# Transposed one-hots from broadcast destination rows instead of TensorE transposes, in a graph attention kernel

**Trace summary.** How to read it: one execution, slowest core, us unless ns; L and a number is a source line. 1 busy time by engine, 2 the same in 40 slices (tenths; PEclk the granted TensorE clock), 3 DMA queues, 4 the chain that set the end, 5 groups by cost and what they waited for, 6 DMA issues and landing times. The chain is left out here.

```text
span 1878.3 us, 41647 instructions
## 1 busy us (share of the span) xinstructions
PE 1548.3 (82%) x9493; PEld 1252.8 (67%) x9494; DVE 1241.8 (66%) x3355; ACT 610.4 (32%) x2088; POOL 1076.6 (57%) x1206
## 2 busy tenths in 40 slices
PE   1999956887979797888979788888786995599996
PEld 0788835775868676677767676767665885366664
DVE  5566645776768676766867676767565997655553
ACT  0111133443434343344444343344332331022221
POOL 3000007777777777777767676767645884444442
PEclk9999977999989898989989898999896555699998
DMA  5344407777777777878778676878666997433331
GB/s 147 114 129 133 135 34 211 215 216 223 221 222 221 222 228 224 230 207 228 225 217 227 193 220 186 227 209 228 190 150 188 274 276 252 145 126 122 120 118 46
DMA packets 129151, 352.14 MB, mean 187 GB/s; under 512 B 21729, under 2 KB 25827, under 8 KB 128445
## 3 DMA queue, kind: packets, MB, share of 16 engines
q0 software_dynamic: 76608, 252.16, 47.9%
q1 hardware_dynamic: 52124, 94.87, 15.6%
HBM read 295.15 MB, written 54.47 MB: 186 GB/s over the span
## 5 line engine op out<-in xcount | busy, mean ns | idle before, releaser
L625 POOL DMA_INDIRECT msg_rows<-node_table,msg_index x840 | 797.3, 949 | 239.7 <-issue 227.1
L805 PE MATMUL msg_ps_sum<-msg_message,msg_hot 128*128 128x260 f32 x3328 | 839.0, 406 | 77.8 <-issue 56.7
L805 PEld LDWEIGHTS msg_ps_sum<-msg_message,msg_hot 128*128 128x128 f32 x3328 | 645.5, 200 | 204.2 <-issue 106.0
L665 DVE TENSOR_TENSOR msg_message<-msg_rows,msg_ps_chain 128x2048 f32<-128x2048 f32 x208 | 473.8, 2278 | 2.2 <-issue 2.0
L664 DVE TENSOR_SCALAR msg_message<-msg_ps_chain 128x32 f32<-128x32 f32 x208 | 39.9, 192 | 258.4 <-PE msg_ps_sum L805 225.2
L266 PE MATMUL nod_ps_v<-proj,nod_xT 128*128 128x264 f32 x784 | 183.7, 388 | 0.0
L706 ACT COPY msg_hotT<-msg_ps_chain 128x512 bf16<-128x512 bf16 x212 | 124.0, 585 | 152.1 <-PE msg_ps_chain L781 123.1
L713 ACT COPY msg_stage<-logit 128x48 bf16 x848 | 161.4, 232 | 21.5 <-issue 7.8
L647 DVE TENSOR_SCALAR msg_hot<-msg_lane,step_dst 128x128 bf16<-128x128 bf16 x856 | 163.8, 268 | 2.6 <-issue 2.5
L266 PEld LDWEIGHTS nod_ps_v<-proj,nod_xT 128*128 128x128 f32 x784 | 146.2, 191 | 22.8
L790 PEld LDWEIGHTS msg_ps_chain<-msg_stage,msg_hotT 128*128 128x128 bf16 x2544 | 92.0, 96 | 85.0 <-ACT msg_hotT L706 48.3
(11 more groups left out here) (184 smaller groups left out, 1537.7 us busy)
## 6 DMA issues: line engine op xcount, KB each, us to landing
msg_rows<-node_table,msg_index POOLq DMA_INDIRECT x840, 4.2
node_table<-nod_row SPq DMA_DIRECT2D x49, 260.0 KB, 2.1
sums<-msg_out SPq DMA_DIRECT2D x49, 260.0 KB
upd_agg<-sums SPq DMA_DIRECT2D x49, 260.0 KB, 3.6
x_rows<-upd_row SPq DMA_DIRECT2D x49, 257.0 KB, 4.0
nod_xt<-in_x SPq DMA_DIRECT2D x48, 256.0 KB, 2.7
upd_xt<-in_x SPq DMA_DIRECT2D x48, 256.0 KB, 4.5
w<-in_L_ffn_W SPq DMA_DIRECT2D x16, 512.0 KB, 10.4
```

The lines of the kernel that those rows point to most:

```text
L625: pool.indirect_dma_start(out=rows[:, r, j], out_offset=None, in_=table, in_offset=bass.IndirectOffsetOnAxis(ap=index[:, r, j:j + 1], axis ...
L665: dve.tensor_tensor(message[:, b, :, 0:D].rearrange("p g (h f) -> p g h f", h=H), rows[:, q, :, 0:D].rearrange("p g (h f) -> p g h f", h=H ...
L805: ins = pe.matmul(ps_sum[:, half * BANK:][:, bass.ds(at, SUM // 2)], hot[:, q, j], message[:, q % 2, j, half * (SUM // 2):(half + 1) * (SU ...
```

**Starting point.**

| | before |
|---|---|
| median of 3 runs | 1880.2 us (1876.04 to 1881.46) |
| the profiled execution | 1880.1 us, span 1878.3 us |
| busy over the span: PE, DVE, ACT, POOL | 1548.3, 1241.8, 610.4, 1076.6 us |
| DMA | 352.14 MB in 129151 packets, mean 187 GB/s |
| mean granted TensorE clock | 0.891 |
| first and last gather of the message phase | 280.08 us, and between 1380 and 1390 us |
| DMA share from 390 to 700 us, from 700 to 1000 us | 0.79, 0.78 |

**Reference program.**

```python
feat_src = (feat @ W_src + b_src).reshape(N, HEADS, OUT_FEATS)   # feat = layernorm(x)
feat_dst = (feat @ W_dst + b_dst).reshape(N, HEADS, OUT_FEATS)
feat_v = (feat @ W_val + b_val).reshape(N, HEADS, OUT_FEATS)
el = einsum('nhf,hf->nh', feat_src, attn_l)
er = einsum('nhf,hf->nh', feat_dst, attn_r)
e = el[src] + er[dst]
e = where(e >= 0, e, 0.2 * e)
exp_e = exp(e - segment_max(e, dst)[dst])
a = exp_e / maximum(segment_sum(exp_e, dst)[dst], 1e-16)
rst = segment_sum(feat_v[src] * a[:, :, None], dst)
```

**Change tried.** In `shift_phase`, the destinations of every step, relative to their block, are also copied as bf16 and stored to DRAM as one long row (`dst_rows`). In `message_phase`, a DMA issued by ScalarE broadcasts the 2,048 destinations of four groups to all 128 partitions (two buffers), and VectorE compares them with the partition's own number, which gives the transposed one-hots of a group in one instruction. The transposes and the copies out of PSUM go. The plain one-hots are compared in f32 at once, so that the widening copies go too. `hotT` has four buffers where it had two.

```diff
 def shift_phase(nc, c, t, table, dst_rows):
+        dst16 = sb("dst16", [P, SCH, P], BF16)
+            sp.wait_ge(dst16_ready, 1)
+            sp.dma_start(dst_rows.rearrange("(c p e) -> p c e", p=P, e=P), dst16[:, :, :]).then_inc(dst16_out, 16)
+            sp.wait_ge(dst16_out, 16)
...
+            act.wait_ge(rows_ready, 2 * SCH)
+            act.copy(dst16[:, :, :], step_rows[:, 1]).then_inc(dst16_ready, 1)
...
 def message_phase(nc, c, table, dst_rows, sums):
-        hot16 = sb("hot16", [P, Q, G, P], BF16)
+        dst_wide = sb("dst_wide", [P, 2, WG, G * P], BF16)
         hot = sb("hot", [P, Q, G, P])
-        hotT = sb("hotT", [P, 2, G, P], BF16)
+        hotT = sb("hotT", [P, S, G, P], BF16)
...
         # VectorE
+            def turned_hots(g, q, turn):
+                dve.wait_ge(dst_in[q // WG % 2], 16 * (turn + 1))
+                dve.tensor_scalar(hotT[:, q % S].rearrange("p g n -> p (g n)"), dst_wide[:, q // WG % 2, q % WG],
+                                  c.part[:, 0:1], None, ALU.is_equal).then_inc(hotT_ready, 1)
             def hots(g, q):
                 wait(dve, summed, g - Q + 1)
                 for j in range(G):
-                    ins = dve.tensor_scalar(hot16[:, q, j], lane16[:, :], c.step_dst[:, bass.ds(g * G + j, 1)], None, ALU.is_equal)
+                    ins = dve.tensor_scalar(hot[:, q, j], c.lane[:, :], c.step_dst[:, bass.ds(g * G + j, 1)], None, ALU.is_equal)
                 ins.then_inc(hot_ready, 1)
...
                     messages(g, q % Q, q % 2)
                     logits(g + 2, (q + 2) % Q, U // Q * k + (q + 2) // Q)
+                    turned_hots(g + 6, (q + 6) % Q, U // Q * k + (q + 6) // Q)
                     hots(g + 6, (q + 6) % Q)
...
         # ScalarE
-            def widen(g, q):
-                act.wait_ge(hot_ready, g + 1)
-                wait(act, summed, g - Q + 1)
-                act.copy(hot[:, q], hot16[:, q]).then_inc(widened, 1)
-            def copy_turned(g, b, n):
-                act.wait_ge(hot_turned, g + 1)
-                wait(act, er_ready, g - 1)
-                act.copy(hotT[:, b], ps_hot[n]).then_inc(hot_copied, 1)
+            def load_dst(w, s, made):
+                wait(act, hotT_ready, made)
+                act.dma_start(dst_wide[:, s].rearrange("p a n -> p (a n)"),
+                              dst_rows[bass.ds(w * (WORD * P), WORD * P)].rearrange("(o n) -> o n", o=1).broadcast_to([P, WORD * P])
+                              ).then_inc(dst_in[s], 16)
...
+                    if q % WG == 0:
+                        load_dst(U // WG * k + q // WG + 2, q // WG % 2, g + WG)
                     exp(g + 2, (q + 2) % S)
-                    widen(g + 5, (q + 5) % Q)
                     indices(g + Q, q % Q, U // 2 * k + (q + Q) // 2)
                     evacuate(act.snap(words[0]), q % WG)
-                    copy_turned(g + S, q % 2, q % S)
                     stage_blocks(g + S, q % 2, act.snap(words[1]), q % WG)
...
         # TensorE
-            def turn(g, q, b):
-                pe.wait_ge(hot_ready, g + 1)
-                wait(pe, messages_ready, g - S + 1)
-                for j in range(G):
-                    ins = pe.transpose(ps_hot[b][:, j], hot16[:, q, j], ident16[:, :])
-                ins.then_inc(hot_turned, 1)
             def spread(g, b, e):
-                pe.wait_ge(hot_copied, g + 1)
+                pe.wait_ge(hotT_ready, g + 1)
                 pe.wait_ge(staged, g + 1)
                 for j in range(G):
                     for part in range(3):
-                        ins = pe.matmul(ps_er[e][:, j], hotT[:, b, j], stage[:, b, j, part], start=part == 0, stop=part == 2)
+                        ins = pe.matmul(ps_er[e][:, j], hotT[:, e, j], stage[:, b, j, part], start=part == 0, stop=part == 2)
...
-                    turn(g + S, (q + S) % Q, q % S)
                     accumulate(g, q)
```

More of the change, by code:

```diff
@@ L405, in _, with shift_phase @@
                       start=True, stop=True).then_inc(brow_done, 1)
-def shift_phase(nc, c, t, table):
+def shift_phase(nc, c, t, table, dst_rows):
     thirds = ((0, 3), (3, 3), (6, 2))
@@ L436, in shift_phase @@
         rows_ready, turned, kept = sem("rows_ready"), sem("turned"), sem("kept")
+        dst16_ready, dst16_out = sem("dst16_ready"), sem("dst16_out")
         top_ready, top_all, flag_ready, ordered = sem("top_ready"), sem("top_all"), sem("flag_ready"), sem("ordered")
@@ L440, in shift_phase, with _ @@
         block = ctx.enter_context(nc.Block())
+        @block.sync
+        def _(sp):
+            sp.wait_ge(dst16_ready, 1)
+            sp.dma_start(dst_rows.rearrange("(c p e) -> p c e", p=P, e=P), dst16[:, :, :]).then_inc(dst16_out, 16)
+            sp.wait_ge(dst16_out, 16)
         def is_wide(eng):
@@ L563, in _, with message_phase @@
                     link(dve.tensor_tensor(rests, rests, parts[:, :, part], ALU.subtract))
-def message_phase(nc, c, table, sums):
+def message_phase(nc, c, table, dst_rows, sums):
     with ExitStack() as ctx:
@@ L572, in message_phase @@
         rows = sb("rows", [P, Q, G, ROW])
-        lane16 = sb("lane16", [P, P], BF16)
-        ident16 = sb("ident16", [P, P], BF16)
-        hot16 = sb("hot16", [P, Q, G, P], BF16)
+        dst_wide = sb("dst_wide", [P, 2, WG, G * P], BF16)
         hot = sb("hot", [P, Q, G, P])
         stage = sb("stage", [P, 2, G, 3, 2 * H], BF16)
-        hotT = sb("hotT", [P, 2, G, P], BF16)
+        hotT = sb("hotT", [P, S, G, P], BF16)
         z = sb("z", [P, S, G, H])
@@ L584, in message_phase @@
         chain = [ps(f"chain{i}", [P, BANK]) for i in range(S)]
-        ps_hot = [b[:, 0:G * P // 2].bitcast(BF16).rearrange("p (g n) -> p g n", g=G) for b in chain]
-        ps_er = [b[:, G * P // 2:G * P // 2 + G * 2 * H].rearrange("p (g n) -> p g n", g=G) for b in chain]
-        weight = [b[:, G * P // 2 + G * 2 * H:G * P // 2 + G * 3 * H].rearrange("p (g h) -> p g h", g=G) for b in chain]
+        ps_er = [b[:, 0:G * 2 * H].rearrange("p (g n) -> p g n", g=G) for b in chain]
+        weight = [b[:, G * 2 * H:G * 3 * H].rearrange("p (g h) -> p g h", g=G) for b in chain]
         ps_sum = ps("sum", [P, 4 * BANK])
         indexed, gathered = sem("indexed"), [sem(f"gathered{q}") for q in range(Q)]
-        hot_ready, hot_turned, hot_copied = sem("hot_ready"), sem("hot_turned"), sem("hot_copied")
+        dst_in, hotT_ready = [sem(f"dst_in{i}") for i in range(2)], sem("hotT_ready")
         er_ready, logits_ready, weights_ready = sem("er_ready"), sem("logits_ready"), sem("weights_ready")
         messages_ready, summed = sem("messages_ready"), sem("summed")
-        widened, staged = sem("widened"), sem("staged")
+        hot_ready, staged = sem("hot_ready"), sem("staged")
         block_done, block_read, out_free = sem("block_done"), sem("block_read"), sem("out_free")
@@ L639, in _ @@
             link = Chain(dve, ordered)
-            dve.tensor_copy(ident16[:, :], c.ident[:, :])
-            link(dve.tensor_copy(lane16[:, :], c.lane[:, :]))
+            def turned_hots(g, q, turn):
+                dve.wait_ge(dst_in[q // WG % 2], 16 * (turn + 1))
+                dve.tensor_scalar(hotT[:, q % S].rearrange("p g n -> p (g n)"), dst_wide[:, q // WG % 2, q % WG],
+                                  c.part[:, 0:1], None, ALU.is_equal).then_inc(hotT_ready, 1)
             def hots(g, q):
@@ L667, in messages @@
                                   weight[q % S].unsqueeze(3).broadcast_to([P, G, H, HD]), ALU.mult).then_inc(messages_ready, 1)
+            for g in range(4):
+                turned_hots(g, g, 0)
             for g in range(6):
@@ L672, in _ @@
             logits(1, 1, 0)
+            for g in range(4, 6):
+                turned_hots(g, g, 0)
             def one_pass(k):
@@ L741, in evacuate @@
                     pass
+            for w in range(2):
+                load_dst(w, w, 0)
             for g in range(Q):
@@ L750, in _ @@
             for g in range(S):
-                widen(g, g)
-                copy_turned(g, g % 2, g)
                 stage_blocks(g, g % 2, act.snap(words[0]), g)
-            widen(S, S)
             exp(0, 0)
@@ L773, in _ @@
             looped(act, None, 1, NPASS, one_pass)
+            for s in range(2):
+                act.wait_ge(dst_in[s], 16 * (NWORD // 2 + 1))
         @block.tensor
         def _(pe):
-            def turn(g, q, b):
-                pe.wait_ge(hot_ready, g + 1)
-                wait(pe, messages_ready, g - S + 1)
-                for j in range(G):
-                    ins = pe.transpose(ps_hot[b][:, j], hot16[:, q, j], ident16[:, :])
-                ins.then_inc(hot_turned, 1)
             def spread(g, b, e):
-                pe.wait_ge(hot_copied, g + 1)
+                pe.wait_ge(hotT_ready, g + 1)
                 pe.wait_ge(staged, g + 1)
@@ L820, in inputs @@
                 def inputs():
-                    pe.wait_ge(widened, g + 1)
+                    pe.wait_ge(hot_ready, g + 1)
```

(6 more changed lines are left out.)

**Effect.** Change in run time: -2.6%.

The kernel after the change took 1829.2 us (median of 4 runs, 1822.2 to 1833.3), the kernel before 1878.1 us beside it: a ratio of 0.9736, with a 95% interval from 0.9697 to 0.9774. That is 49 us less.

The account below looks back on a forecast made before the run. GpSimd's gathers were taken as the floor, about 1,830 us, with TensorE and VectorE setting the other 50 us. From 1,880 us, 20 come back and 2 are added: 1,862 us, range 1,835 to 1,892.

Parts of the forecast that it names:

- The floor: Message phase: GpSimd's gather issue, 105 pairs at 10.05 us, at least 1,055 us, limits any gain to about 1,830 us.
- The failed step: GpSimd's waits for index copies in the message phase: of 50.9 us, 20 expected back, stalls at block and loop ends staying.
- The transposes were booked: TensorE in the message phase: loses the transposes, 84.9 us busy with 63.0 us idle before them.
- two copies fewer per group: ScalarE in the message phase: losing these copies also shortens the way from a block's end back to TensorE; no separate size.
- The new compare: VectorE, one 128x512 compare per group: at most 0.37 us each, 77 us in 208 groups.
- The f32 one-hots: VectorE's plain one-hots, 268 ns each in bf16: comparing in f32 may add 10 to 30 us.
- VectorE's idle time ahead of the messages: Message phase: 258.4 us idle, 225.2 of them for TensorE, into which VectorE's added work was to fit.
- 4.3 us per group: VectorE's work per group after the change, below the gathers' 5.03 us; it becomes the next limit behind them.
- The broadcasts: Message phase DMA: they add about 27 MB to 352 MB, with the engines some 78% busy.
- The feared way to 1,910 us: VectorE fails to catch up after TensorE's stalls, or broadcasts land late: 30 us more GpSimd waits; slower by over 0.3%: 0.21.
- The start: Start of the kernel: the extra copy, store and first broadcasts cost 1 or 2 us.

**Why the prediction was too small.**

The prediction had the direction right and the size wrong: 1,862 us, in a range from 1,835 to 1,892, against 1,829 measured.

**The main cause.** The 49 us come from the jumps of the loop. In passes of 16 groups TensorE stands still at each of the 11 jumps back; with four transposes per group in the pass this took 73 us in all, mostly in two stops (4.2 and 3.0 us at one jump), and without them 51 us, in one: the second stop, 27.6 us over the jumps, is what went. The first sums behind a jump then begin at half the clock (at that jump they took 6.58 us before the change and 5.67 after it, where the next group's take 3.74). Each jump so put the whole pipeline back, index copies came late, and GpSimd waited 50.9 us for them. After the change it waits for none.

That the jumps count is shown by the kernel before with passes of 104 groups, which has no jump back: it took 1829.3 us with all transposes and copies in place, and the kernel after took 1821.4 us with such passes. So the change is worth 49 us with the jumps and 8 without. That TensorE's part of the jump is what the change took away is shown by the transposes put back alone: the second stop was back with 26.7 us, GpSimd's wait was 52.0 us and the time 1890.2 us. With one transpose per group instead of four the second stop was 5.7 us, the wait 13.6 us and the time 1838.4 us.

That TensorE waits there for its own instructions, beyond the part of the first stop that goes to VectorE's messages, is inferred. The Trainium skill, "Runtime: NRT & Kernel Launch", section "Instruction fetch mechanics", says that a taken branch to code outside the window that the engine holds makes it wait for a fetch by DMA. The traces agree: in the kernel before with passes of 8 groups the instruction queue q8 moved 23 packets where it had moved 206, and TensorE had no stop over 0.5 us ahead of its first work of a pass. That kernel still took 1868.8 us, with 42.7 us of GpSimd's wait. At each of its 24 jumps ScalarE stood still for 4.4 to 6.0 us, and at the one looked at TensorE then waited 4.5 us for ScalarE's staging. So TensorE's second stop is what this change removed, and not all that a jump can cost.

**The floor, right.** The prediction took 105 pairs of groups at 10.05 us of gather issue as a floor of about 1,830 us that the change can't pass. The pace after is still 10.05 us per pair, and the time is 1,829 us. The 1821.4 us with passes of 104 groups lie below it, but not by the gathers, which took 1062.7 us there and 1062.6 in the kernel after; what follows the last gather was shorter.

**The failed step.** The prediction expected 20 of GpSimd's 50.9 us to come back, "the stalls at block ends and loop ends staying". All 50.9 came back, for the stalls at the loop ends were just what shrank: TensorE's stops there went from 73 to 51 us. The transposes were booked as 84.9 us of work and 63.0 us of idle time before them, without a look at where that time lay. About 46 of the 63.0 us were 11 stops right behind a jump, and the 27.6 us behind the transposes there stood in another group of rows, that of the sums. Away from the jumps little changed: the group intervals there had a mean of 4.92 us before and 4.87 after.

**ScalarE.** The prediction counted two copies fewer per group as a help at the ends of blocks. With both put back alone the kernel took 1834.2 us (0.9807 of before, interval 0.9757 to 0.9856, beside 0.9697 to 0.9774 for the change): the intervals overlap, so these runs show no part of the gain in the copies.

**VectorE, right.** The new compare was estimated at 0.37 us from a 569 ns copy; it took 368 ns. The f32 one-hots took 296 ns for 268, 29 us in all, at the upper end of the 10 to 30 us given. VectorE's idle time ahead of the messages took this in, as forecast: 258.4 us became 102.8. That it would need 4.3 us per group was a little too much: the shortest interval, without a gap on VectorE, is 4.1 us.

**The broadcasts, right.** They were put at 27 MB and brought 28.3; the DMA engines were busy for 84% from 500 to 800 us, and VectorE waited for a broadcast once, for 4.6 us at the start. The feared way to 1,910 us, VectorE unable to catch up, had no ground: the work came on top of idle time that it had.

**The start.** The 1 or 2 us put down for the extra copy and store can't be told: the first gather started at 284.3 us for 280.1, but at 279.1 to 282.8 us in six other kernels with the same store.

**What stays open.** Why four transposes per group bring a second stop of some 3 us at most jumps, where one leaves 0.4 to 0.7 us. Moving them to the end of the pass or behind the sums left the stops as long or made them longer, so it isn't their place. It may be the length of the pass or where its parts fall among the fetches; no run here tells these apart. Nor is all of the 45 us traced by which the intervals at the jumps shrank: from the last matmuls of a pass to the end of the next sums TensorE took 36 us less over the 11 jumps, 29 of them in stops and transposes and 7 in the sums.

**What to carry to other kernels.**

Where an engine's idle time stands in one group of rows, look in the timeline at where it lies before spreading it over the count: eleven stops at loop jumps are another thing than 208 small ones, and another edit removes them. Ask of a loop first what its jump costs on each engine; here the length of the pass, one number, was worth as much as the change (1829.3 us with passes of 104 groups in the kernel before, 1829.2 us with the change). And where a producer with a fixed pace sets a floor, the most that a change can bring is that producer's wait, and it may come back whole.

**What the runs showed that was not expected.**

In the profiled executions the time less GpSimd's wait for index copies is 1,821 to 1,838 us in all eleven kernels measured here, which took 1,821 to 1,919: the one wait tells the time to within some 1%.

With one instruction more ahead of VectorE's loop (the copy that makes a bf16 identity for the transposes put back) there is a stop between the two instructions of the messages, 30.7 us in all, or about 2.8 us for each jump. The groups by line show it with four transposes per group put back ahead of the sums; the same line of the kernel after has no idle time:

```profile
L680 DVE TENSOR_TENSOR msg_message<-msg_rows,msg_ps_chain 128x2048 f32<-128x2048 f32 x208 | 473.7, 2277 | 30.7 <-issue 30.7
```

With one transpose per group put back instead of four this stop is there too, 28.4 us in all, and the time is 1838.4 us, so the stop alone doesn't explain the 1890.2 us with four. It may be part of why that kernel came out slower than the one before the change; no run shows it.
